# A decoder layer on one core: the second attention's order, a pause on POOL, and the first transfers divided

**Profile.** The page is one execution under the profiler, slowest core; times in us unless marked ns, Lnnn a source line. Parts: engine busy times, 40 slices in busy tenths (PEclk is TensorE's granted clock), DMA queues, the critical chain, the costliest instruction groups (busy, mean ns, idle before and its releaser), DMA issues.

```text
span 151.1 us, 2620 instructions
## 1 busy us (share of the span) xinstructions
PE 139.0 (92%) x856; PEld 99.4 (66%) x856; DVE 98.1 (65%) x278; ACT 93.2 (62%) x185; POOL 76.4 (51%) x123
## 2 busy tenths in 40 slices
PE   7999998999999699999799599999999999999950
PEld 2679775656666357577468378876887888888620
DVE  0388898989369500556686775774468866776974
ACT  3276635995943542479866766656567566676761
POOL 8600994489349990003453546654365566654000
PEclk9999999999999955999999999999999999999996
DMA  4839984000000000360143033400843345300013
GB/s 119 247 66 297 359 307 153 0 4 4 0 0 4 0 4 8 108 169 25 46 148 127 7 139 131 121 26 25 265 131 116 105 135 128 127 28 0 2 42 97
DMA packets 9625, 14.44 MB, mean 96 GB/s; under 512 B 1662, under 2 KB 4718, under 8 KB 9356
## 3 DMA queue, kind: packets, MB, share of 16 engines
q1 hardware_dynamic: 9324, 13.75, 29.4%
q10 hardware_dynamic: 288, 0.52, 0.9%
HBM read 13.69 MB, written 0.59 MB: 94 GB/s over the span
## 4 chain that ended last, share of the span: by engine, by line
PE 44%; DVE 15%; issue 15%; POOL 13%; DMA 5%; ACT 4%; POOLq 1%; DVEq 0%; ACTq 0%
POOL ek L826 13%; DMA pT<-comb_d 4%; PE bank L428 4%; PE bank L662 3%; PE bank L664 3%; PE bank L663 3%; PE bank L338 3%; PE bank L345 3%; DVE bank L1080 2%; PE bank L481 2%; DVE alo L1086 2%; PE bank L546 2%; PE bank L520 2%; DVE y L898 2%; PE bank L675 2%
## 5 line engine op out<-in xcount | busy, mean ns | idle before, releaser
L826 POOL TENSOR_TENSOR ek<-ek,pT 128x512 f32<-128x512 f32 x30 | 38.7, 1291 | 43.1 <-ACT ek L1119 40.8
L1080 DVE SCALAR_TENSOR_TENSOR bank<-bank,b_sb,ek 128x512 f32<-128x512 f32 x34 | 25.7, 757 | 20.8 <-POOL ek L826 19.2
L1119 ACT ACTIVATE ek<-bank,b_sb 128x512 f32<-128x512 f32 x34 | 23.4, 688 | 15.4 <-PE bank L664 15.3
L662 PE MATMUL bank<-x2hi,w1hi 128*128 128x512 f32 x68 | 27.8, 409 | 3.1 <-DVE alo L1086 3.1
L1119 ACT ACTIVATE stacks<-bank,mult_sb 128x512 fp32r<-128x512 f32 x34 | 23.4, 687 | 7.1 <-DVE bank L1080 5.9
L664 PE MATMUL bank<-x2hi,w1lo 128*128 128x512 f32 x68 | 26.8, 394 | 0.0
L663 PE MATMUL bank<-x2lo,w1hi 128*128 128x512 f32 x68 | 26.7, 392 | 0.0
L1086 DVE SCALAR_TENSOR_TENSOR alo<-bank,mult_sb,stacks 128x512 fp32r<-128x512 f32 x34 | 25.3, 743 | 1.0 <-ACT stacks L1119 0.9
L662 PEld LDWEIGHTS bank<-x2hi,w1hi 128*128 128x128 f32 x68 | 12.8, 188 | 9.0 <-DVE alo L1086 5.0
L664 PEld LDWEIGHTS bank<-x2hi,w1lo 128*128 128x128 f32 x68 | 12.8, 188 | 3.0
L663 PEld LDWEIGHTS bank<-x2lo,w1hi 128*128 128x128 f32 x68 | 12.8, 188 | 2.5
(11 more groups left out here) (189 smaller groups left out, 236.3 us busy)
## 6 DMA issues: line engine op xcount, KB each, us to landing
pT<-comb_d SPq DMA_DIRECT2D x30, 256.0 KB, 3.2
early<-w1T_d SPq DMA_DIRECT2D x1, 1536.0 KB, 7.7
late<-w2T_d SPq DMA_DIRECT2D x1, 1088.0 KB, 5.4
early<-w1T_d SPq DMA_DIRECT2D x1, 640.0 KB, 4.6
early<-xT_d ACTq DMA_DIRECT2D x2, 256.0 KB, 4.4
x_sb<-x_d SPq DMA_DIRECT2D x1, 512.0 KB, 9.8
out_d<-y SPq DMA_DIRECT2D x4, 128.0 KB, 1.8
wA_sb<-wA_d SPq DMA_DIRECT2D x1, 256.0 KB, 3.9
```

The costliest lines, as they stand in the source:

```text
L662: mm(bk[:], w1hi[:, u, c], x2hi[:, s, :], start=True, stop=False)
L826: pool.tensor_tensor(gl[:, n % 2, :], gl[:, n % 2, :], comb_bc[:, s, e % UPL, :], ALU.mult).then_inc(S["gc_ready"], 1)
L1080: dve.scalar_tensor_tensor(out=bank[HBANK[n % 3]][:], in0=bank[HBANK[n % 3]][:], scalar=b1_sb[:, u, 0:1], in1=gl[:, n % 2, :], op0=add_, o ...
L1119: return nc.scalar.activation(out, in_, f, **kw)
```

**Old kernel.**

- median of 3 runs: 153.23 us (152.84 to 153.42)
- profiled execution, its own time: 153.2 us
- its span, first to last instruction: 151.1 us
- TensorE busy: 139.0 us (92%)
- VectorE busy: 98.1 us (65%)
- ScalarE busy: 93.2 us (62%)
- POOL busy: 76.4 us (51%)
- mean granted TensorE clock: 0.970

**Computes.**

```python
x = layernorm(x + linear_attention(x))       # phi(q) (phi(k)^T v) / (phi(q) sum phi(k)), phi = elu + 1
x = layernorm(x + masked_attention(x, ctx))  # 16 heads, softmax over 154 keys
x = layernorm(x + experts(x))                # top 3 of 15 gated experts, and a shared one
# experts: scores = softmax(x gate^T); the three largest, divided by their sum, weigh
# fc2(gelu(g) * h * mult) of each expert; the shared expert counts for two units
```

**Change tried.** Four things. The first transfers are divided and put in another order: `wA` in three pieces, `xT` in three, `x` and the first bias ahead of the other biases, with semaphores to match (`ld_wq`, `ld_xTh`, `ld_wv` for two transfers, `ld_wo` for `wo` and `wop` together), and 7 warm products in place of 9. TensorE's list of the second attention gets another order, with other dummy products. POOL makes five of the `w1lo` earlier and then waits for `sel_ready` before `w2lo`. On DVE `maxima(9)` goes ahead of `maxima_split(0, 1)`; on ACT `den_inverse(0)`, `gate_exp(0)`, `comb_copy(0)` and `w2hi` stand at other places.

```diff
-WARM = 9
+WARM = 7
...
         def _(sp):
-            sp.dma_start(wA_sb[:], wA).then_inc(S["ld_wA"], 16)
+            sp.dma_start(wA_sb[:, D:3 * D], wA[:, D:3 * D]).then_inc(S["ld_wA"], 16)
+            sp.dma_start(xT_sb[:, N:2 * N], xT[:, N:2 * N]).then_inc(S["ld_xT1"], 16)
+            sp.dma_start(wA_sb[:, 0:D], wA[:, 0:D]).then_inc(S["ld_wq"], 16)
             sp.dma_start(ctx_sb[:], ctxT).then_inc(S["ld_ctx"], 16)
-            sp.dma_start(wv_sb[:], wv).then_inc(S["ld_wv"], 16)
             sp.dma_start(wks_sb[:], wks).then_inc(S["ld_wks"], 16)
...
-            for i, v in enumerate((boA, bv, boX)):
+            sp.dma_start(x_sb[:], x.rearrange("b (k p) d -> p (b k) d", p=P)).then_inc(S["ld_x"], 16)
+            sp.dma_start(bo_bc[:, 0, :], boA.partition_broadcast(P)).then_inc(S["ld_bias"], 16)
+            sp.dma_start(wA_sb[:, 3 * D:4 * D], wA[:, 3 * D:4 * D]).then_inc(S["ld_wv"], 16)
+            sp.dma_start(wv_sb[:], wv).then_inc(S["ld_wv"], 16)
+            for i, v in ((1, bv), (2, boX)):
                 sp.dma_start(bo_bc[:, i, :], v.partition_broadcast(P)).then_inc(S["ld_bias"], 16)
-            sp.dma_start(x_sb[:], x.rearrange("b (k p) d -> p (b k) d", p=P)).then_inc(S["ld_x"], 16)
...
             for t in range(NT):
+                if t == 2:
+                    pe.wait_ge(S["ld_xTh"], 16)
                 if t == TPB:
                     pe.wait_ge(S["ld_xT1"], 16)
...
+            pe.wait_ge(S["ld_wq"], 16)
...
             max_transposes(0)
-            keep_clock(7, 3)
+            keep_clock(7, 2)
             scores_T(0)
+            scores(10)
             keep_clock(7, 1)
-            scores(10)
-            keep_clock(7, 2)
             scores_T(2)
             keep_clock(7, 2)
             scores(12)
-            keep_clock(7, 1)
             scores_T(4)
-            keep_clock(7, 1)
+            pv(0, 0)
+            scores(14)
             x2_transposes(0, 0)
             x2_transposes(0, 1)
-            scores(14)
             keep_clock(7, 1)
-            pv(0, 0)
+            scores_T(6)
             pv(0, 1)
-            scores_T(6)
             keep_clock(7, 1)
             max_transposes(1)
-            keep_clock(7, 1)
+            keep_clock(7, 2)
             router(0)
             keep_clock(7, 3)
             scores_T(8)
             keep_clock(7, 1)
             pv(0, 2)
             pv(0, 3)
             scores_T(10)
-            keep_clock(7, 2)
+            keep_clock(7, 3)
             scores_T(12)
             keep_clock(7, 2)
             pv(1, 0)
             pv(1, 1)
-            comb_transposes(0)
-            keep_clock(7, 1)
             scores_T(14)
             keep_clock(7, 2)
+            comb_transposes(0)
             wo_x(0)
+            keep_clock(7, 1)
             pv(1, 2)
             pv(1, 3)
...
+            for u in range(8, 13):
+                w1lo_stage(u)
             pool.wait_ge(S["mlo_ready"], 4)
-            for u in range(8, U):
+            for u in range(13, U):
                 w1lo_stage(u)
+            pool.wait_ge(S["sel_ready"], 1)
             for u in range(U):
                 w2lo_stage(u)
...
             maxima(8)
+            maxima(9)
             maxima_split(0, 1)
-            maxima(9)
...
-            for b in range(B):
-                act.dma_start(xT_sb[:, b * N:(b + 1) * N], xT[:, b * N:(b + 1) * N]).then_inc(S[f"ld_xT{b}"], 16)
+            act.dma_start(xT_sb[:, 0:2 * P], xT[:, 0:2 * P]).then_inc(S["ld_xT0"], 16)
+            act.dma_start(xT_sb[:, 2 * P:N], xT[:, 2 * P:N]).then_inc(S["ld_xTh"], 16)
...
                 if n == 5:
                     x2_hi(0)
+                if n == 7:
                     w2hi_stage(4, 8)
-                if n == 7:
                     w2hi_stage(8, WA)
+                if n == 9:
+                    gate_exp(0)
+                if n == 11:
+                    den_inverse(0)
                 if n == 13:
                     w2hi_stage(WA, U)
-                if n == 9:
-                    gate_exp(0)
-                    den_inverse(0)
-                if n == 13:
-                    comb_copy(0)
+            comb_copy(0)
             if XK == 16:
                 attended_rsqrt(0)
             den_inverse(1)
```

More of the change, by code:

```diff
@@ L186, in build @@
         res = y
-        names = ("warm_ready ld_xT0 ld_xT1 ld_wA ld_x ld_ctx ld_wks ld_wqs ld_bias ld_wv ld_wo ld_wop ld_gate ld_w1a ld_w1b ld_w2 ld_small "
+        names = ("warm_ready ld_xT0 ld_xT1 ld_wA ld_x ld_ctx ld_wks ld_wqs ld_bias ld_wv ld_wo ld_wq ld_gate ld_w1a ld_w1b ld_w2 ld_small "
                  "c_mm0 c_mvt0 c_on0 c_gate0 c_lg0 c_comb0 c_wop0 lomask_ready y2a_ready yT0_ready yT1_ready c_ident c_ident16 c_headmask qm_ready rln_ready c_maskf c_mask16 c_misc c_va0 c_zero "
@@ L198, in build @@
                  "w1hi_ready w1lo_ready w2hi_ready w2lo_ready g_mm h_mm gelu_done gc_ready a_ready ahi_ready alo_ready fc2_mm "
-                 "ld_bqk yt_mm y3_ready st3_done mv3_ready lnv3_done rstd3_ready res_ready stored").split()
+                 "ld_bqk yt_mm ld_xTh st3_done mv3_ready lnv3_done rstd3_ready res_ready stored").split()
         S = {n: sem(n) for n in names}
@@ L296, in _ @@
             sp.wait_ge(S["c_wop0"], 1)
-            sp.dma_start(wop_sb[:, 1, :], wop[:, 3, :]).then_inc(S["ld_wop"], 16)
+            sp.dma_start(wop_sb[:, 1, :], wop[:, 3, :]).then_inc(S["ld_wo"], 16)
             for u in range(3):
@@ L300, in _ @@
                     r = 32 * w + DH * u
-                    sp.dma_start(wop_sb[r:r + DH, 0, :], wop[32 * w:32 * w + DH, u, :]).then_inc(S["ld_wop"], 16)
+                    sp.dma_start(wop_sb[r:r + DH, 0, :], wop[32 * w:32 * w + DH, u, :]).then_inc(S["ld_wo"], 16)
             sp.wait_ge(S["num_mm"], 4)
@@ L390, in values @@
             def values():
-                pe.wait_ge(S["ld_wv"], 16)
+                pe.wait_ge(S["ld_wv"], 32)
                 pe.wait_ge(S["kst_full"], 1)
@@ L456, in constant_row @@
                 pe.wait_ge(S["mvbc_ready"], 1)
-                pe.wait_ge(S["ld_wo"], 16)
+                pe.wait_ge(S["ld_wo"], 224)
                 for b in range(B):
@@ L556, in wo_x @@
                 pe.wait_ge(S["on_ready"], b + 1)
-                pe.wait_ge(S["ld_wop"], 208)
+                pe.wait_ge(S["ld_wo"], 224)
                 pe.wait_ge(S["c_mvt0"], 2)
```

**Forecast.** The second attention was taken as bound by TensorE's order, partly dummy products, its end at half clock. 0.44 + 0.80 + 0.88 + 2.96 = 5.08 us; 153.2 - 5.1 = 148.1 us, range 147.3 to 151.6.

**After the run.** The kernel now needs 3.6% less time.

The kernel after takes 147.87 us (median of 4 runs, 147.42 to 149.77) against 153.21 (4 runs, 152.84 to 153.42) on the same chip: **5.3 us faster**; the ratio is 0.9641 [0.9612, 0.9669] without the execution of 149.77 us, in which the clock fell. Forecast were 148.1 us in a range of 147.3 to 151.6.

What follows compares the result with a forecast made beforehand.

Steps and rivals of the forecast that it cites:

- The start: First transfers and warm products: products start some 0.87 us sooner but at the lower clock, worth half, 0.44 us.
- Rival 2: At the start, transfers land after the seventh warm product and the clock's rise slips: up to 151.4 us; chance 0.06.
- Rival 3: At the start, the last bias lands late and holds up `xb`: up to 2 us lost, 150.1 us; chance 0.07.
- Up to `scores_T(8)`: Second attention from the first `max_transposes`: five fewer dummy products save 1.08 us, about 0.3 returns as waiting; net -0.80 us.
- To `scores_T(12)`: Second attention from `scores_T(8)`: 5.03 us becomes 4.15, with 0.3 of waiting left; -0.88 us.
- POOL's pause: POOL waits before `w2lo` during the first gates: gates end 1.3 us sooner, counted as nothing in the sum.
- The end of the attention: `scores_T(12)` to the last `pv`: 9.86 us becomes 6.9 at full clock, -2.96 us if the clock holds.
- Does the clock hold?: End of second attention: with TensorE's standing cut from 1.35 to 0.3 us, the clock was taken to hold.
- the rival: Skill's rule for the attention's end: falls need waits of several microseconds, so the clock falls as before, 151.1 us.
- Rival 1: The clock still falls at the end of the attention, 2.96 us is not won: 151.1 us; chance 0.15.
- Rival 4: The clock falls in the experts instead, at the second gates: 151.5 us; chance 0.07.
- Rival 5: Fewer dummies: the clock falls already at `router(0)`, low until the last `pv`, slower at 156.7 us; chance 0.08.

**Why the prediction was right.**

The prediction's stretches in the profile before and in the second profile after; starts of the same products in the two timelines, us. The first line ends at the first `scores`. The starts that no row above shows, before and after:

```profile
26.92 0.45 PE L481 MATMUL bank<-stacks 32*128 32x154 f32 x4 [0.24 <-DVE stacks L934]
...
34.56 0.45 PE L520 MATMUL bank<-stacks 32*128 32x154 f32 x4
```
```profile
26.70 0.45 PE L489 MATMUL bank<-stacks 32*128 32x154 f32 x4 [0.24 <-DVE stacks L942]
...
34.33 0.45 PE L528 MATMUL bank<-stacks 32*128 32x154 f32 x4
...
45.70 0.45 PE L528 MATMUL bank<-stacks 32*128 32x154 f32 x4
```

| stretch | before | after | measured | forecast |
|---|---|---|---|---|
| start | 26.92 | 26.70 | -0.22 | -0.44 |
| first `scores` to `scores_T(0)` | 7.64 | 7.63 | -0.01 | in the next |
| to `scores_T(8)` | 11.91 | 11.37 | -0.54 | -0.80 |
| to `scores_T(12)` | 5.03 | 4.23 | -0.80 | -0.88 |
| to the residual | 9.86 | 6.77 | -3.09 | -2.96 |
| the rest | 89.76 | 89.66 | -0.10 | 0 |
| span | 151.12 | 146.36 | -4.76 | -5.08 |
| outside the span | 2.08 | 1.73 | -0.35 | 0 |

That the whole came out, 5.1 us between the two profiled executions, is partly luck: two terms that were too large are made up by one that the prediction put at nothing. What lies outside the span was taken to stay at 2.1 us, but over all runs on record its mean is 1.98 us with the old start and 1.73 with the new one, whatever the attention, so the new start goes with some 0.25 us less there. Why is open.

**The start.** The first product was right (4.15 forecast, 4.02 measured), but not what it waits for: the 4.15 was a landing, and the first weights had landed at about 3.4; the seventh warm product, forecast to end at 4.07, set the start. That sooner products run slower was right too, but "nothing in the rows moves the rise" was not: how many of the sixteen records are slow differs between executions of one kernel. The sixteen take 3.73 us in one profile after, 4.53 and 4.77 in two others. Ahead of the first product for the queries, ten profiles with the new start need 7.75 to 8.85 us, mean 8.40; four with the old one 8.44 to 9.40, mean 8.88: 0.48 us, about the half that was taken, though the means lie closer together than the profiles of one kind spread. Rival 2 did not happen: the transfers landed before the last warm product ended, and TensorE did not stand. Rival 3 did not either: the last bias landed 5.0 us after its issue (8.6 before), and in the first profile of the kernel after, where it took 7.4 and `xb` did wait for it until 14.41, `y` came at 17.34 and waited for TensorE's product.

By the estimate worked out in the prediction from the Trainium skill, "DMA: Bandwidth & Descriptors", "Anatomy of one DMA", whose figures are fitted on another issue path, halving the transfer would bring its landing 0.3 us forward. The traces go against it here: 256 KB landed after 3.8 to 4.2 us in four profiles, 128 KB after 2.6 to 2.8 in ten, with other transfers under way in all of them. That allowed the first product to come 1.00 us sooner; what set its time were the two warm products left out.

**Up to `scores_T(8)`.** The term was mis-sized by a miscount: between the first `max_transposes` and `scores_T(8)` stood 16 dummies, not 17, so four fewer, 0.86 us. With that the prediction's own sum gives -0.56, and -0.55 was measured. The one taken out ahead of `scores_T(0)` was given back in full as waiting (0.22; 0.3 had been allowed), and blocks that now follow each other without a dummy pay 0.1 for the change of shape.

**To `scores_T(12)`.** The wait of 0.34 us was forecast as 0.3, and the stretch 4.23 as 4.15. That POOL's pause is worth nothing in time was right, as the run without it shows; the gates' 1.3 us was right as well, but more than half of it is not the pause's.

**The end of the attention.** 6.77 us for 6.9, and the first expert product at 58.41 for "near 58". What the clock is worth here is shown: with 6.8 us of it at 0.50 this stretch takes 9.86, with it at 1.00 throughout it takes 6.86 in the old order (the start alone: 51.29 to 58.15, where the residual begins) and 6.77 in the new one. The order itself is worth 0.09 in this stretch.

**Does the clock hold?** The conclusion was right, the reason only in part. The prediction took the standing still of 1.35 us for the cause of the fall. For it: with the wait shortened (four runs of four) or filled (seven of ten) the clock held, where before it held in ten of 62. Against it as the whole cause: the start alone kept the wait of 1.37 us and held the clock in its profile, and in five of 12 runs; the new order held it with 0.96 us of standing; the two falls in the scores came after hardly any. So standing still made the fall likelier, and did not decide it. Nor was the order alone enough: with the old start the clock fell in three executions of four, in the profiled one in the scores. The prediction priced start and order apart; of the change's two parts neither alone brought the 3 us of the clock in most executions, only both together did, and that they came owes something to luck. Four executions are few; `den_inverse(0)` moved alone held the clock with the old start, so what the start has to do with it is open. The same for the rival: the Trainium skill, "TensorE: Matmul & The Clock Gate", "HAM oscillation", lays falls to waits of several microseconds. No such wait stands ahead of any of the falls profiled here (the longest is 1.35 us), so that rule accounts for none of them, and the runs do not settle what does. The forecast that hung on it, a fall as before and 151.1 us, did not come.

**Rivals.** Rival 1 did not come: in no profile of the new order with its dummies was the clock low at its end. Rival 4 did not: 1.00 from 78 to 88 us. Rival 5, too few dummies, is real but lies further off: with all 21 left out it came, ahead of `router(0)` even; how many it takes was not tried. What came instead in two executions of 14 was not on the list: a fall earlier, in the scores (149.77, in the profile; 150.48 has the same granted clock, 0.965, and no profile). They lie inside the range.

**Open** is what decides whether and where the clock falls; that it differs from execution to execution of one kernel, as does its rise at the start, is shown, what ties the two together is not. Nor was it tried to move the scores' own dummies.

**What to carry to other kernels.**

Read the granted clock beside the chain of waits: a stretch at half speed hides as "busy", and here 3 of the 5 us lay in it. Ask, too, whether two parts of a change are worth the same apart as together: here the new order held its clock in nearly all executions only with the new start. A wait of one microsecond on TensorE may cost its own length or several times that, so compare many executions before an edit is credited with it, and read an edit's worth from its own stretch. An engine taken off another one's way pays only if the next in the queue is ready to use the time: the pause of POOL's copies won 0.43 of its 1.45 us, and some 1.3 once TensorE's order followed. A place in the list that is freed can be lost again at the next wait, as the residual's was.

**What was not expected of the hardware.**

- The same kernel on the same chip runs with or without a fall of the clock: the kernel before took 149.63 to 153.51 us on one chip. The first products speed up at different times too (the same sixteen in 3.73 to 4.77 us).
- The clock fell with TensorE hardly idle: 0.48 us in the 8.3 before the fall at 28.4 us. Without the 21 dummies it stayed at 0.50 for 23.7 us although TensorE was busy for 22.81 of them.
- VectorE's four normalisations of 128 x 128 take 2.56 us beside POOL's copies and 1.11 without; the gates take 1.90 us alone, 2.45 beside `w2lo` and 3.19 beside `w1lo`.
- The 64 KB of a bias, one row spread over all partitions, land after 4.2 to 5.0 us in one profile of the kernel after and 5.3 to 7.4 in another (3.9, 6.2 and 8.6 before), the 128 KB of `wA` after 2.6 and 2.8.
- With the new start the time outside the span, ahead of the first or behind the last instruction, is some 0.25 us shorter (mean 1.73 for 1.98).
